# Self-attention with the values as weights: 512 columns of probabilities stream through two 64-column sides of the array, and transposes turn the output

## The chip, the cores and the metric

The kernel runs on one core of one Trainium2 chip. Time is device microseconds (us) of one execution, lower is better. The core has five engines that each work through their own instruction stream: TensorE (PE; its weight loads are shown apart as PEld), VectorE (DVE), ScalarE (ACT), GpSimd (POOL), and SyncE (SP), which issues most DMA transfers. They meet only at semaphores.

## The reference

Four graph layers run one after the other on x (16 batches, 512 nodes, 128 features), each with a residual sum and a layer norm. The change is in the last, a self-attention with four heads of 32 features:

```python
qkv = h @ W
q, k, v = ...                       # per batch and head: 512 x 32
mask = jnp.where(adj == 0, -jnp.inf, 0.0)
scores = jnp.einsum('bhid,bhjd->bhij', q, k) / np.sqrt(HEAD_DIM) + mask
attn = jax.nn.softmax(scores, axis=-1)
out = jnp.einsum('bhij,bhjd->bhid', attn, v)
...
x = _layernorm(x + out)
```

## The kernel before

The whole of x stays on the core (`x_all`). `build` calls the four layers in turn; the last is `self_attention` (L1507). Each engine runs the same list of slots there. A slot t handles one tile: 128 of the 512 keys of one head (`c = t % C`, C = 4), so a head is 4 slots, a batch is 16 (`TILES`), and a loop body is two batches (`BT` = 32 slots). There are 16 batches, so 256 tiles and 64 heads. The order of the work on an engine is just the order in which its `slot` function is written; what differs in time between engines is written as an offset of t.

In slot t the engines do this:

- TensorE: `turned_scores(t)` computes the scores of tile t with the keys on the partitions (L1803) and adds the mask by an identity matmul (L1805). `scores(t + 8)` computes the scores of a tile two heads later the other way round (L1786), only to find each query's lowest masked value. Then `output` for a quarter of a head that lies 5 slots back: four fp32 matmuls (L1816), with 128 x 128 of the probabilities as weights and 33 columns streaming (32 values and a column of ones, which gives the softmax's denominator).
- VectorE: `mask_scores(t + 8)` (L1702) reduces the scores to the row's minimum, and once a head `split_low` (L1708, L1710) splits the four minima in a high and a low part. `low_row` on TensorE (L1793) turns them to a row, `row` on ScalarE (L1668) copies that row into the operand `t_stack` of `turned_scores` of the next head.
- ScalarE: `exponent(t)` (L1641) takes the exponential from the bank of tile t into `prob`.
- VectorE, once a head: the reciprocal of the denominators (L1763) and the product with the output (L1765), into `o_all`. Once a batch GpSimd adds the residual (L1627), VectorE makes the statistics and applies the norm (L122, L126, L147), and SyncE stores.
- Once a batch, in the slots 8, 10, 12 and 14: the projections of a later batch (`v`, `turn_x`, `q`, `k`, lines L96 to L98 and L1828), all through the one bank M, each followed by a copy on ScalarE (L1646, L1653, L1661) and, but for v, a subtraction on VectorE (L1715, L1720).

Banks: two for the scores (S), two for the turned scores (T), two for the outputs (O), one M, and one for the small row (R). TensorE may therefore be two tiles ahead of VectorE's mask and two ahead of ScalarE's exponential:

```python
wait(pe, masked_done, g, t - 2)      # scores
wait(pe, exp_done, g, t - 2)         # turned_scores
```

Of the kernel before, what the change touches and what calls it, by code (L numbers as in the profile page):

```python
# [22 lines left out]
ALU = mybir.AluOpType  # L23
# [1451 lines left out]
BT = BODY * TILES  # L1475
BHD = BODY * HEADS
FAR = 1.5 * 2.0 ** 127

# [28 lines left out]
def self_attention(nc, d, x, out, keep):  # L1507
# [9 lines left out]
    with ExitStack() as ctx:  # L1517
# [25 lines left out]
        s_ready, masked_done, t_ready, exp_done = (count(n, BT) for n in ("s_ready", "masked_done", "t_ready", "exp_done"))  # L1543
        low_hi, low_lo, row_ready, row_done, o_ready, rec_done, o_done = (count(n, BHD) for n in (
            "low_hi", "low_lo", "row_ready", "row_done", "o_ready", "rec_done", "o_done"))
# [3 lines left out]
        TAIL = 14  # L1549

# [28 lines left out]
        def _(sp):  # L1579
# [15 lines left out]
            def slot(g, t, inside):  # L1595
                if t % C == C - 1 and inside(t // C + BHD, C):
                    restack(g, t // C + BHD)
                if t % TILES == 13 and inside((t - 29) // TILES, TILES):
                    n = (t - 29) // TILES
# [8 lines left out]
        def _(pool):  # L1608
# [13 lines left out]
            def slot(g, t, inside):  # L1622
                if t % TILES == 6 and inside((t - 22) // TILES, TILES):
                    n = (t - 22) // TILES
                    wait_apart(pool, o_done, g, HEADS * (n + 1) - 1)
# [10 lines left out]
        def _(act):  # L1636
            def exponent(g, t):
                m, c = t // C, t % C
                wait(act, t_ready, g, t)
                wait(act, o_ready, g, m - 4)  # L1640
                act.activation(prob[:, m % 4, c], ps[:, T + t % 2], ACT.Exp, scale=-1.0).then_inc(exp_done.sem, 1)  # L1641
# [16 lines left out]
            def v_copy(g, n):  # L1658
                wait(act, v_ready, g, n)
                wait(act, o_ready, g, HEADS * (n - 1) - 1)  # L1660
# [9 lines left out]
            def start():  # L1670
                credit(act, exp_done, xt_hi, qk_hi, v_done, row_done)
                act.copy(ident_r[:], ident[:]).then_inc(identity, 1)
# [23 lines left out]
        def _(dve):  # L1696
# [53 lines left out]
            def slot(g, t, inside):  # L1750
                if inside(t + AHEAD):
                    mask_scores(g, t + AHEAD)
                if t % C == 0 and inside(t // C + 1, C):
                    split_low(g, t // C + 1)
                if t % C == 1 and inside((t - 9) // C, C):
                    m = (t - 9) // C
                    j, h = m // HEADS % BODY, m % HEADS
                    if h == 0:
                        wait(dve, norm.summed, g, m // HEADS - 2)
                    bank = ps[:, O + m % 2, 0:C * (DH + 1)].rearrange("p (c d) -> p c d", c=C)  # L1760
                    wait(dve, o_ready, g, m)
                    wait(dve, o_done, g, m - 2)
                    dve.reciprocal(recip[:, m % 2], bank[:, :, DH]).then_inc(rec_done.sem, 1)  # L1763
                    wait(dve, rec_done, g, m)
                    dve.tensor_tensor(o_all[:, j, :, h * DH:(h + 1) * DH], bank[:, :, 0:DH],  # L1765
                                      recip[:, m % 2].unsqueeze(2).to_broadcast([P, C, DH]), ALU.mult
                                      ).then_inc(o_done.sem, 1)
                if t % TILES == 8 and inside((t - 24) // TILES, TILES):
                    norm.dve_stats(dve, g, (t - 24) // TILES)
                if t % TILES == 11 and inside((t - 27) // TILES, TILES):  # L1770
                    n = (t - 27) // TILES
                    norm.dve_apply(dve, g, n, lambda c: batch_of(g, n)[:, :, c].rearrange("p a d -> p (a d)"))
# [6 lines left out]
        def _(pe):  # L1779
# [26 lines left out]

            def output(g, m, q):

                j, h = m // HEADS % BODY, m % HEADS
                if q == 0:  # L1810
                    wait(pe, exp_done, g, C * m + C - 1)
                    wait(pe, o_done, g, m - 2)
                    if h == 0:
# [37 lines left out]
            def start():  # L1851
                credit(pe, s_ready, xt_ready, qk_ready, v_ready, t_ready, o_ready, row_ready)
                pe.wait_ge(identity, 1)
# [93 lines left out]
```

## Time and profile before

| | before |
|---|---|
| median of 3 runs | 1641.64 us (1640.88 to 1641.83) |
| profiled execution, span from first to last instruction | 1639.4 us |
| TensorE busy in it | 1477.5 us (90%) |
| VectorE busy | 896.3 us (55%) |
| ScalarE busy | 576.9 us (35%) |
| GpSimd busy | 282.2 us (17%) |
| DMA queues' share | 11.6% |

The self-attention takes the last part of the span, from the first instruction of L1828 at about 1124.8 us. The profiled execution is one of its own; the page gives its span, which lies 2.2 us under the runs' median.

### The profile page before, as it was taken

How to read it: one execution, taken by the hardware profiler on the slowest of the kernel's cores; microseconds unless marked ns; L12 is line 12 of the kernel's file. 1: busy time of each engine (PE TensorE's matmuls, PEld its weight loads, DVE VectorE, ACT ScalarE, POOL GpSimd, SP SyncE). 2: the span in 40 equal slices, each digit the busy share in tenths (PEclk: the TensorE clock that was granted, in tenths of full speed). 3: DMA queues.
4: the chain of work that ended last, by engine and by line, in shares of the span. 5: the costliest groups of instructions: out<-in, count | busy, mean ns of one | idle time of the engine just before them, and what ended most of it. 6: DMA issues, size and time to landing. Idle time of an engine off the chain costs nothing. (4 is left out here: it accounts for less than half of the span.)

```text
span 1639.4 us, 25733 instructions
## 1 busy us (share of the span) xinstructions
PE 1477.5 (90%) x8096; PEld 1257.9 (77%) x8096; DVE 896.3 (55%) x2586; ACT 576.9 (35%) x1079; POOL 282.2 (17%) x333
## 2 busy tenths in 40 slices
PE   5899999995999899989999919674999999999997
PEld 4688988884768767957966818573799999999997
DVE  6623343434545655665574573594556556556553
ACT  2211202111444354344444404321444444444443
POOL 0054334213100200020010033152011111121001
PEclk9999999997899999999999959875899999999998
DMA  6010000002000000000000020001322222222210
GB/s 165 0 33 20 13 13 26 0 0 83 1 1 1 1 0 0 0 0 0 0 0 1 1 98 1 1 0 39 78 58 66 58 64 61 64 54 66 61 43 14
DMA packets 39354, 48.45 MB, mean 30 GB/s; under 512 B 5495, under 2 KB 23421, under 8 KB 39037
## 3 DMA queue, kind: packets, MB, share of 16 engines
q1 hardware_dynamic: 39292, 47.69, 11.6%
q8 instruction: 32, 0.52, 0.1%
q14 instruction: 30, 0.24, 0.0%
HBM read 18.31 MB, written 4.19 MB: 14 GB/s over the span
## 5 line engine op out<-in xcount | busy, mean ns | idle before, releaser
L1816 PEld LDWEIGHTS t_banks<-t_v,t_prob 128*128 128x128 f32 x2048 | 269.5, 192 | 22.0
L1702 DVE CUSTOM_DVE_ANT_0 t_masked<-t_banks,t_mask 128x512 f32<-128x512 f32 x256 | 176.2, 690 | 136.0 <-PE t_banks L1786 136.0
L1816 PE MATMUL t_banks<-t_v,t_prob 128*128 128x33 f32 x2048 | 250.5, 267 | 0.0
L1641 ACT ACTIVATE t_prob<-t_banks 128x512 f32<-128x512 f32 x256 | 153.1, 598 | 187.1 <-PE t_banks L1805 186.9
L880 ACT ACTIVATE d_gates<-d_banks,d_gate_bias 128x256 f32<-128x256 f32 (+2 forms) x312 | 163.1, 567 | 109.7 <-PE d_banks L98 106.1
L96 PE MATMUL d_banks<-d_h_split,d_wih_split 128*128 128x256 f32 (+2 forms) x312 | 149.5, 479 | 14.4 <-DVE d_h_split L720 10.6
L98 PE MATMUL d_banks<-d_h_split,d_wih_split 128*128 128x256 f32 (+2 forms) x312 | 148.9, 477 | 0.0
L97 PE MATMUL d_banks<-d_h_split,d_wih_split 128*128 128x256 f32 (+2 forms) x312 | 148.8, 477 | 0.0
L1803 PE MATMUL t_banks<-t_stack 98*128 98x512 f32 x256 | 117.3, 458 | 0.4 <-ACT t_stack L1668 0.4
L134 POOL TENSOR_SCALAR ln_var_eps<-ln_mean_var 128x4 f32<-128x4 f32 x48 | 13.0, 271 | 587.2 <-DVE ln_mean_var L126 587.2
L1786 PE MATMUL t_banks<-t_stack 96*128 96x512 f32 x256 | 103.3, 406 | 0.0
L1805 PE MATMUL t_banks<-t_mask_t,t_ident_r 128*128 128x512 f32 x256 | 101.7, 397 | 0.0
L96 PEld LDWEIGHTS d_banks<-d_h_split,d_wih_split 128*128 128x128 f32 x312 | 64.6, 207 | 46.5 <-issue 15.4
L147 DVE TENSOR_SCALAR x_all<-ln_sum,ln_mean_var,ln_rstd 128x128 f32 (+1 forms) x256 | 74.2, 354 | 33.9 <-POOL ln_rstd L139 33.4
L98 PEld LDWEIGHTS d_banks<-d_h_split,d_wih_split 128*128 128x128 f32 x312 | 65.8, 211 | 27.0 <-issue 13.6
L97 PEld LDWEIGHTS d_banks<-d_h_split,d_wih_split 128*128 128x128 f32 x312 | 64.7, 207 | 22.0 <-issue 10.8
L1627 POOL TENSOR_TENSOR ln_sum<-x_all,t_o_all 128x512 f32<-128x512 f32 x16 | 20.5, 1280 | 346.5 <-DVE t_o_all L1765 346.5
L504 ACT CAST base_split<-ps_base 128x512 fp32r<-128x512 f32 x32 | 18.8, 588 | 156.8 <-PE ps_base L98 156.8
L927 DVE SCALAR_TENSOR_TENSOR d_h<-d_gates,d_tc 128x512 f32<-128x512 f32 (+2 forms) x88 | 48.0, 545 | 44.8 <-ACT d_tc L886 44.8
L139 POOL TENSOR_TENSOR ln_rstd<-ln_var_eps,ln_power 128x4 f32<-128x4 f32 x64 | 67.7, 1058 | 11.8 <-POOL ln_var_eps L134 8.9
L98 PE MATMUL ps_z<-g_split,base_split 128*128 128x384 f32 x192 | 64.3, 335 | 0.0
L96 PE MATMUL ps_z<-g_split,base_split 128*128 128x384 f32 x192 | 64.3, 335 | 0.0
(347 smaller groups left out, 3302.9 us busy)
## 6 DMA issues: line engine op xcount, KB each, us to landing
t_stack<-t_qk SPq DMA_DIRECT2D x192, 128.0 KB, 2.4
x_all<-in_x SPq DMA_DIRECT2D x16, 256.0 KB, 5.4
xt<-in_xT SPq DMA_DIRECT2D x16, 256.0 KB, 2.6
out<-x_all SPq DMA_DIRECT2D x16, 256.0 KB, 2.3
s_adjt<-in_adjT SPq DMA_DIRECT2D x1, 1024.0 KB, 5.5
s_adj<-in_adj SPq DMA_DIRECT2D x1, 1024.0 KB, 7.8
d_at<-in_adjT SPq DMA_DIRECT2D x1, 1024.0 KB, 5.3
d_wih<-in_WihT SPq DMA_DIRECT2D x1, 1024.0 KB, 5.1
```

The source lines that it names most:

```text
L96: pe.matmul(out, lhs[0], rhs[0], start=start, stop=False)
L97: pe.matmul(out, lhs[0], rhs[1], start=False, stop=False)
L98: return pe.matmul(out, lhs[1], rhs[0], start=False, stop=stop)
L139: pool.tensor_tensor(self.rstd[:, k, :], self.var_eps[:, k, :], self.power[:], ALU.pow).then_inc(self.rooted.sem, 1)
L147: last = dve.tensor_scalar(out(c), self.sum[:, k, c, :], self.mean_var[:, k, c, 0:1], self.rstd[:, k, c:c + 1], ALU.subtract, ALU.mult)
L880: act.activation(gates[:, k % 2, GATE[gate], 0:columns(k)], ps[:, n % RING, 0:columns(k)], ACT.Tanh, bias=gate_b[:, p - 1, GATE[gate]:GATE ...
L1641: act.activation(prob[:, m % 4, c], ps[:, T + t % 2], ACT.Exp, scale=-1.0).then_inc(exp_done.sem, 1)
L1702: dve.tensor_tensor_reduce(masked[:, t % 2], ps[:, S + t % 2], mask[:, c], 1.0, -BIG, ALU.add, ALU.min, low[:, m % 4, c:c + 1]).then_inc(m ...
L1786: pe.matmul(ps[:, S + t % 2], stack[0:96, j, h, 0, c * P:(c + 1) * P], stack[0:96, j, h, 1], start=True, stop=True).then_inc(s_ready.sem, 1)
L1803: pe.matmul(ps[:, T + t % 2], stack[:, j, h, 1, c * P:(c + 1) * P], stack[:, j, h, 0], start=True, stop=False)
L1805: pe.matmul(ps[:, T + t % 2], ident_r[:], mask_t[:, c], start=False, stop=True).then_inc(t_ready.sem, 1)
L1816: last = pe.matmul(ps[:, O + m % 2, q * (DH + 1):(q + 1) * (DH + 1)], prob[:, m % 4, c, q * P:(q + 1) * P], v_w[:, j, c, h], start=c == 0, ...
```

## The change

The output is now computed the other way round, and for two heads (a pair, `u`) at a time. The values are the weights: 128 keys x 64 columns (32 values, the column of ones, and 31 columns of zeros), and 512 columns of probabilities stream. The even head of a pair stands in the columns 0 to 63 of the array and the odd one in 64 to 127, both writing the same bank O on different partitions. A pair takes two halves of two key tiles each: the first half in the slot `t % 8 == 7`, the second in `t % 8 == 3`. The result lies with the features on the partitions, so ScalarE copies it to SBUF (`o_copy`, one slot after the second half), TensorE turns it back with four fp32 transposes into a bank U (`turn_output`, two slots later), and VectorE takes reciprocal and product for both heads at once in the slot after. The sum, the norm and the store come two slots later than before. `prob` keeps its four heads.

```diff
-        v_w = sb("t_v", [P, BODY, C, HEADS, DH + 1])
+        v_w = sb("t_v", [P, BODY, C, HEADS, SIDE])
-        recip = sb("t_recip", [P, 2, C])
+        recip = sb("t_recip", [P, 2, C, 2])
+        o_t = sb("t_o_t", [P, 2, N])
-        S, T, O, M, R = 0, 2, 4, 6, 7
+        S, T, O, U, M, R = 0, 2, 4, 5, 6, 7
...
-                wait(act, o_ready, g, m - 4)
+                wait(act, o_ready, g, m // 2 - 2)
...
+            def o_copy(g, u):
+
+                wait(act, o_ready, g, u)
+                wait(act, o_turned, g, u - 2)
+                act.copy(o_t[:, u % 2], ps[:, O]).then_inc(o_copied.sem, 1)
...
+                if t % (2 * C) == 4 and inside((t - 12) // (2 * C), 2 * C):
+                    o_copy(g, (t - 12) // (2 * C))
...
                 dve.memset(v_w[:, :, :, :, DH], 1.0)
+                dve.memset(v_w[:, :, :, :, DH + 1:], 0.0)
...
+                if t % (2 * C) == 7 and inside((t - 15) // (2 * C), 2 * C):
+                    u = (t - 15) // (2 * C)
...
+                    dve.reciprocal(recip[:, u % 2], bank[:, :, :, DH]).then_inc(rec_done.sem, 1)
...
-            def output(g, m, q):
+            def output(g, u, half):
 
-                j, h = m // HEADS % BODY, m % HEADS
-                if q == 0:
-                    wait(pe, exp_done, g, C * m + C - 1)
-                    wait(pe, o_done, g, m - 2)
-                    if h == 0:
-                        wait(pe, v_done, g, m // HEADS)
+                j, pair = u // PAIRS % BODY, u % PAIRS
+                wait(pe, exp_done, g, 2 * C * u + C + 2 * half + 1)
+                if half == 0:
+                    wait(pe, o_copied, g, u - 1)
+                    if pair == 0:
+                        wait(pe, v_done, g, u // PAIRS)
+                for c in (2 * half, 2 * half + 1):
+                    for side in range(2):
+                        last = pe.matmul(ps[side * SIDE:(side + 1) * SIDE, O], v_w[:, j, c, 2 * pair + side],
+                                         prob[:, (2 * u + side) % 4, c], start=c == 0, stop=c == C - 1,
+                                         tile_position=(0, side * SIDE))
+                if half == 1:
+                    last.then_inc(o_ready.sem, 1)
+
+            def turn_output(g, u):
+
+                wait(pe, o_copied, g, u)
+                wait(pe, o_done, g, u - 1)
                 for c in range(C):
-                    last = pe.matmul(ps[:, O + m % 2, q * (DH + 1):(q + 1) * (DH + 1)],
-                                     prob[:, m % 4, c, q * P:(q + 1) * P], v_w[:, j, c, h],
-                                     start=c == 0, stop=c == C - 1)
-                if q == C - 1:
-                    last.then_inc(o_ready.sem, 1)
+                    cols = slice(c * P, (c + 1) * P)
+                    last = pe.transpose(ps[:, U, cols], o_t[:, u % 2, cols], ident[:])
+                last.then_inc(o_turned.sem, 1)
...
-                if inside((t - 5) // C, C):
-                    output(g, (t - 5) // C, (t - 5) % C)
+                for phase, half in ((7, 0), (11, 1)):
+                    if t % (2 * C) == phase % (2 * C) and inside((t - phase) // (2 * C), 2 * C):
+                        output(g, (t - phase) // (2 * C), half)
+                if t % (2 * C) == 6 and inside((t - 14) // (2 * C), 2 * C):
+                    turn_output(g, (t - 14) // (2 * C))
```

The first place is TensorE's stream in the middle of the stage, before, from the slot of one small row to the next slots. L1803, L1805 and L1786 are the three score matmuls of a slot, L1816 the output, and L1793 the small row.

```order
L1803 MATMUL t_banks<-t_stack 128x512
L1805 MATMUL t_banks<-t_mask_t,t_ident_r 128x512
L1786 MATMUL t_banks<-t_stack 128x512
L1816 MATMUL t_banks<-t_v,t_prob 128x33 x4
L1793 MATMUL t_banks<-t_ident_r,t_low_split 2x128 x4
L1803 MATMUL t_banks<-t_stack 128x512
L1805 MATMUL t_banks<-t_mask_t,t_ident_r 128x512
L1786 MATMUL t_banks<-t_stack 128x512
L1816 MATMUL t_banks<-t_v,t_prob 128x33 x4
```

In the changed kernel the same engine has this at the same place of a pair. L1818, L1820 and L1801 are the three score matmuls, L1808 the small row, L1844 the transposes, and L1832 a half of the output.

```order
L1818 MATMUL t_banks<-t_stack 128x512
L1820 MATMUL t_banks<-t_mask_t,t_ident_r 128x512
L1801 MATMUL t_banks<-t_stack 128x512
L1808 MATMUL t_banks<-t_ident_r,t_low_split 2x128 x4
L1818 MATMUL t_banks<-t_stack 128x512
L1820 MATMUL t_banks<-t_mask_t,t_ident_r 128x512
L1801 MATMUL t_banks<-t_stack 128x512
L1844 MATMUL t_banks<-ident,t_o_t 128x128 x4
L1818 MATMUL t_banks<-t_stack 128x512
L1820 MATMUL t_banks<-t_mask_t,t_ident_r 128x512
L1801 MATMUL t_banks<-t_stack 128x512
L1832 MATMUL t_banks<-t_prob,t_v 64x512 x4
```

The output, which stood in each slot, has left three of four slots; the fourth has four matmuls of 512 columns, and the small row now follows the score matmuls directly.

The second place is ScalarE in the slots after a second half: L1646 is the exponential, L1673 the new copy of the output, L1679 the copy of the small row, and L63 the arithmetic of the semaphore values.

```order
L1646 ACTIVATE t_prob<-t_banks 128x512
L63 REGISTER_ALU
L1673 COPY t_o_t<-t_banks 128x512
L63 REGISTER_ALU
L1646 ACTIVATE t_prob<-t_banks 128x512
L63 REGISTER_ALU
L1646 ACTIVATE t_prob<-t_banks 128x512
L63 REGISTER_ALU x2
L1679 CAST t_stack<-t_banks 2x512
```

Before, only exponentials and the copy of the small row stood there; the new copy delays the exponential behind it.

## Rows read from the trace of the kernel before

**Rows 1.** The page's summary: busy time of each engine, and TensorE over 40 slices.
```profile
PE 1477.5 (90%) x8096; PEld 1257.9 (77%) x8096; DVE 896.3 (55%) x2586; ACT 576.9 (35%) x1079; POOL 282.2 (17%) x333
...
PE   5899999995999899989999919674999999999997
...
PEclk9999999997899999999999959875899999999998
```

**Rows 2.** Busy time in one stretch: us, then each engine, granted clock, DMA.
```profile
1172.10:1620.00 447.90, 447.90 (x3269) 413.10 (x3267) 261.02 (x939) 207.02 (x359) 57.87 (x67) 1.00 0.25 57
```

**Rows 3.** Timeline of TensorE, one slot: start, length, instruction.
```profile
1400.66 0.40 PE L1786 MATMUL t_banks<-t_stack 96*128 96x512 f32 x1
1400.89 0.97 PE L1816 MATMUL t_banks<-t_v,t_prob 128*128 128x33 f32 x8
1401.70 0.48 PE L1803 MATMUL t_banks<-t_stack 98*128 98x512 f32 x1
1402.02 0.39 PE L1805 MATMUL t_banks<-t_mask_t,t_ident_r 128*128 128x512 f32 x1
1402.25 0.40 PE L1786 MATMUL t_banks<-t_stack 96*128 96x512 f32 x1
```

**Rows 4.** The copy of the values, once a batch, in the loop: durations, first and last start.
```profile
L1661 ACT COPY t_v<-t_banks x15: 586/587/587, 1171.7 to 1588.9; 128x512 f32<-128x512 f32 x15
```

**Rows 5.** The output's loads and matmuls: ns min/median/max, first and last start.
```profile
L1816 PEld LDWEIGHTS t_banks<-t_v,t_prob x2048: 188/192/338, 1164.1 to 1629.9; 128*128 128x128 f32 x187
L1816 PE MATMUL t_banks<-t_v,t_prob x2048: 191/277/403, 1164.3 to 1629.9; 128*128 128x33 f32 x187
```

**Rows 6.** Wide fp32 matmuls of the first stage, same columns.
```profile
L393 PE MATMUL s_ps_w<-s_ck,s_colsum x16: 486/486/488, 61.4 to 66.3; 128*128 128x384 f32 x16
```

**Rows 7.** fp32 transposes, and a load of 64 columns, same columns.
```profile
L388 PE MATMUL s_ps_a<-s_ident,s_pair x16: 272/421/450, 58.2 to 61.3; 128*128 128x128 f32 x16
L1339 PEld LDWEIGHTS e_turn<-ident,e_e_all x2: 109/111/113, 1039.7 to 1039.7; 128*64 128x64 f32 x2
```

**Rows 8.** Timeline of TensorE in the stage's first slots, before and at the first output.
```profile
1161.37 0.40 PE L1786 MATMUL t_banks<-t_stack 96*128 96x512 f32 x1
...
1162.07 0.39 PE L1786 MATMUL t_banks<-t_stack 96*128 96x512 f32 x1
1162.82 0.50 PE L1803 MATMUL t_banks<-t_stack 98*128 98x512 f32 x1 [0.35 <-ACT t_stack L1668]
...
1163.39 0.40 PE L1786 MATMUL t_banks<-t_stack 96*128 96x512 f32 x1
...
1164.34 0.98 PE L1816 MATMUL t_banks<-t_v,t_prob 128*128 128x33 f32 x8
1165.15 0.41 PE L1793 MATMUL t_banks<-t_ident_r,t_low_split 128*2 128x128 f32 x4
1165.39 0.44 PE L1803 MATMUL t_banks<-t_stack 98*128 98x512 f32 x1
```

**Rows 9.** Timeline of VectorE at the same time.
```profile
1163.98 0.69 DVE L1702 CUSTOM_DVE_ANT_0 t_masked<-t_banks,t_mask 128x512 f32<-128x512 f32 x1 [0.62 <-PE t_banks L1786]
...
1164.79 0.17 DVE L1710 TENSOR_TENSOR t_low_split<-t_low,t_low_split 128x4 fp32r<-128x4 f32 x1
```

**Rows 10.** Groups by line: busy us, mean ns, idle before and its releaser.
```profile
L1702 DVE CUSTOM_DVE_ANT_0 t_masked<-t_banks,t_mask 128x512 f32<-128x512 f32 x256 | 176.2, 690 | 136.0 <-PE t_banks L1786 136.0
L1627 POOL TENSOR_TENSOR ln_sum<-x_all,t_o_all 128x512 f32<-128x512 f32 x16 | 20.5, 1280 | 346.5 <-DVE t_o_all L1765 346.5
L1653 ACT CAST t_qk<-t_banks 128x512 fp32r<-128x512 f32 x32 | 18.8, 586 | 37.5 <-PE t_banks L98 37.5
L1765 DVE TENSOR_TENSOR t_o_all<-t_banks,t_recip 128x128 f32<-128x128 f32 x64 | 18.7, 292 | 2.2
L1763 DVE RECIPROCAL t_recip<-t_banks 128x4 f32<-128x4 f32 x64 | 11.4, 178 | 11.2 <-PE t_banks L1816 11.2
```

**Rows 11.** The timeline's end, TensorE's last records and VectorE's last product.
```profile
1623.78 6.55 PE L1816 MATMUL t_banks<-t_v,t_prob 128*128 128x33 f32 x48
...
1630.58 0.29 DVE L1765 TENSOR_TENSOR t_o_all<-t_banks,t_recip 128x128 f32<-128x128 f32 x1
```

**Rows 12.** Groups by line at the stage's start, columns as in rows 10.
```profile
L1828 PE MATMUL t_banks<-t_ident_r,t_x_split 128*128 128x128 f32 x128 | 20.0, 305 | 14.4 <-DVE t_stack L1730 12.6 <-DVE t_qk L1720 1.1 <-issue 0.7
...
L1730 DVE MEMSET t_stack<- 2x4096 f32 x1 | 3.5, 3472 | 0.9 <-issue 0.9
```

More of the change, by code:

```diff
@@ L1476 @@
 BHD = BODY * HEADS
+PAIRS = HEADS // 2
+BP = BODY * PAIRS
+SIDE = P // 2
 FAR = 1.5 * 2.0 ** 127
@@ L1543, in self_attention @@
         s_ready, masked_done, t_ready, exp_done = (count(n, BT) for n in ("s_ready", "masked_done", "t_ready", "exp_done"))
-        low_hi, low_lo, row_ready, row_done, o_ready, rec_done, o_done = (count(n, BHD) for n in (
-            "low_hi", "low_lo", "row_ready", "row_done", "o_ready", "rec_done", "o_done"))
+        low_hi, low_lo, row_ready, row_done = (count(n, BHD) for n in ("low_hi", "low_lo", "row_ready", "row_done"))
+        o_ready, o_copied, o_turned, rec_done, o_done = (count(n, BP) for n in (
+            "o_ready", "o_copied", "o_turned", "rec_done", "o_done"))
         filled, identity, stored = sem("t_filled"), sem("t_identity"), sem("t_stored")
@@ L1548, in self_attention @@
         AHEAD = 2 * C
-        TAIL = 14
+        TAIL = 16
         def run(eng, prologue, slot):
@@ L1597, in slot @@
                     restack(g, t // C + BHD)
-                if t % TILES == 13 and inside((t - 29) // TILES, TILES):
-                    n = (t - 29) // TILES
+                if t % TILES == 15 and inside((t - 31) // TILES, TILES):
+                    n = (t - 31) // TILES
                     wait_apart(sp, norm.normed, g, n)
@@ L1622, in slot @@
             def slot(g, t, inside):
-                if t % TILES == 6 and inside((t - 22) // TILES, TILES):
-                    n = (t - 22) // TILES
-                    wait_apart(pool, o_done, g, HEADS * (n + 1) - 1)
+                if t % TILES == 8 and inside((t - 24) // TILES, TILES):
+                    n = (t - 24) // TILES
+                    wait_apart(pool, o_done, g, PAIRS * (n + 1) - 1)
                     wait_apart(pool, norm.normed, g, n - 2)
@@ L1670, in start @@
             def start():
-                credit(act, exp_done, xt_hi, qk_hi, v_done, row_done)
+                credit(act, exp_done, xt_hi, qk_hi, v_done, row_done, o_copied)
                 act.copy(ident_r[:], ident[:]).then_inc(identity, 1)
@@ L1754, in slot @@
                     split_low(g, t // C + 1)
-                if t % C == 1 and inside((t - 9) // C, C):
-                    m = (t - 9) // C
-                    j, h = m // HEADS % BODY, m % HEADS
-                    if h == 0:
[L1759 to L1766, printed above, removed]
+                if t % (2 * C) == 7 and inside((t - 15) // (2 * C), 2 * C):
+                    u = (t - 15) // (2 * C)
+                    j, pair = u // PAIRS % BODY, u % PAIRS
+                    if pair == 0:
+                        wait(dve, norm.summed, g, u // PAIRS - 2)
+                    bank = ps[:, U].rearrange("p (c x e) -> p c x e", c=C, x=2)
+                    wait(dve, o_turned, g, u)
+                    wait(dve, o_done, g, u - 2)
+                    dve.reciprocal(recip[:, u % 2], bank[:, :, :, DH]).then_inc(rec_done.sem, 1)
+                    wait(dve, rec_done, g, u)
+                    dve.tensor_tensor(o_all[:, j, :, pair * SIDE:(pair + 1) * SIDE].rearrange("p c (x e) -> p c x e", x=2),
+                                      bank[:, :, :, 0:DH],
+                                      recip[:, u % 2].unsqueeze(3).to_broadcast([P, C, 2, DH]), ALU.mult
@@ L1767, in slot @@
                                       ).then_inc(o_done.sem, 1)
[L1768 to L1771, printed above, removed]
+                if t % TILES == 10 and inside((t - 26) // TILES, TILES):
+                    norm.dve_stats(dve, g, (t - 26) // TILES)
+                if t % TILES == 13 and inside((t - 29) // TILES, TILES):
+                    n = (t - 29) // TILES
@@ L1805, in turned_scores @@
                 pe.matmul(ps[:, T + t % 2], ident_r[:], mask_t[:, c], start=False, stop=True).then_inc(t_ready.sem, 1)
-            def output(g, m, q):
-                j, h = m // HEADS % BODY, m % HEADS
-                if q == 0:
-                    wait(pe, exp_done, g, C * m + C - 1)
-                    wait(pe, o_done, g, m - 2)
-                    if h == 0:
-                        wait(pe, v_done, g, m // HEADS)
-                for c in range(C):
-                    last = pe.matmul(ps[:, O + m % 2, q * (DH + 1):(q + 1) * (DH + 1)],
-                                     prob[:, m % 4, c, q * P:(q + 1) * P], v_w[:, j, c, h],
-                                     start=c == 0, stop=c == C - 1)
-                if q == C - 1:
-                    last.then_inc(o_ready.sem, 1)
+            def output(g, u, half):
+                j, pair = u // PAIRS % BODY, u % PAIRS
+                wait(pe, exp_done, g, 2 * C * u + C + 2 * half + 1)
+                if half == 0:
+                    wait(pe, o_copied, g, u - 1)
+                    if pair == 0:
+                        wait(pe, v_done, g, u // PAIRS)
[9 more added lines that the diff above has]
+                wait(pe, o_done, g, u - 1)
+                for c in range(C):
+                    cols = slice(c * P, (c + 1) * P)
+                    last = pe.transpose(ps[:, U, cols], o_t[:, u % 2, cols], ident[:])
+                last.then_inc(o_turned.sem, 1)
             def turn_x(g, n, before=2):
@@ L1851, in start @@
             def start():
-                credit(pe, s_ready, xt_ready, qk_ready, v_ready, t_ready, o_ready, row_ready)
+                credit(pe, s_ready, xt_ready, qk_ready, v_ready, t_ready, o_ready, o_turned, row_ready)
                 pe.wait_ge(identity, 1)
```

2 lines of the change are left out of this document (1 added, 1 removed).

## The prediction

> **What bounds the kernel now.** I read three views in this order. First the page's own summary [rows 1]: TensorE is busy 90% of the span, the last slices are all nines, and the granted clock there is full speed, the 2.4 GHz level. The reader is to see that the last third, which is the stage that the diff touches, has no gap in TensorE at all. Second, the stretch 1172.1 to 1620.0 alone [rows 2]: of 447.90 us TensorE is busy 447.90, VectorE 261.02 and ScalarE 207.02. So in this stage each microsecond taken from TensorE's stream is a microsecond of time, as long as the other two keep up. Third, the timeline of TensorE inside the stage [rows 3]: from one score matmul (L1786) to the next are 1402.25 − 1400.66 = 1.59 us, and 0.81 of them (1400.89 to 1401.70) are the eight records of the output (L1816). Two records are one fp32 matmul, so those are the four matmuls of a slot.
>
> One batch is 16 slots. The copy of the values (L1661) happens once a batch: 15 copies from 1171.7 to 1588.9 [rows 4], 417.2 / 14 = **29.8 us a batch**. By hand: 16 x 1.59 = 25.4, and the rest, 4.4, is the projections, the turning of x and the small rows.
>
> **What is removed.** An output record loads 128 columns of fp32 weights (192 ns) and streams only 33 columns [rows 5]; records follow each other every 0.81 / 8 = 0.101 us. What a slot costs without output is shown by the first slots of the stage, before any output is due [rows 8]: L1786 at 1161.37 and again at 1162.07, **0.70 us**. So the removal is worth 1.59 − 0.70 = 0.89 a slot, 14.2 us a batch, and leaves 29.8 − 14.2 = 15.6.
>
> **What is added on TensorE.** A half of an output is four fp32 matmuls of 512 columns, eight records. The price of such a record: the fp32 matmuls of 384 columns ran 16 records from 61.4 to 66.3, 4.9 / 15 = 0.327 us each [rows 6]. That is 768 columns at 2.4 GHz (0.320) and 7 ns, so an fp32 record streams twice its columns, and one of 512 takes 1024 / 2.4 = 0.427, with the rest **0.43 us**. The weight load is hidden behind a stream this long.
>
> Now the disputed part. If both 64-column sides stream at once, eight records need not take 8 x 0.43. But the program issues both records of one side, then both of the other. The second record of a side needs its side free, and the other side's first is behind it. So the records run as: one alone, then three steps in which two run together, then one alone: 5 x 0.43 = 2.15 us. Each change of side may also expose a weight load of 64 columns. In [rows 7] a 64-column load takes about 0.11 us in all; a load for a waiting 128-column weight holds a matmul up by about 0.08 (the matmul L1803 to L1805 is 0.31 apart in [rows 3], where the pitch is 0.23 to 0.24). For the three later side changes that is 0 to 0.33. No row of this trace shows two matmuls in two sides; the bounds are 1.72 (perfect halving) and 3.44 (no overlap). I take **2.3 us a half**: the order of issue, 2.15, with half of the load's cost. Four halves a batch: 9.2.
>
> Four fp32 transposes a pair: the 16 of L388 ran from 58.2 to 61.3, 3.1 / 15 = 0.207 each [rows 7]. Eight a batch: 1.66.
>
> **What waits appear.** Before, 0.81 us of output in each slot hid every handoff. Now six or seven of eight slots are only 0.70 long. The one that I find uncovered is the small row: VectorE masks the last tile of a head and splits its minima, then TensorE turns them (L1793) one slot later. In the first slots [rows 8, 9], L1786 starts at 1163.39, the mask runs from 1163.98, the split ends at 1164.96: 1.57, with a handoff about 1.63 us. From that L1786 TensorE has its own 0.23 and one bare slot of 0.70 to do, 0.93 in all (the output begins at 1164.34), and the 0.81 of output just hid the rest (L1793 starts at 1165.15). Without it TensorE stands 1.63 − 0.93 = **0.70 us**. It occurs at every fourth slot. In the slot of the value projection (1.3 us) and of the query projection (0.7) it is covered, so two times a batch: 1.4. The other handoff, row copy on ScalarE to the next turned scores (0.35 idle at 1162.82), now has the 2.3 us half between, because the halves stand in the last slot of each head. VectorE can run at most two masks behind the scores; it catches up during the half.
>
> **Off the path.** The copy of 512 columns on ScalarE costs about 586 ns, as L1653 does [rows 10], two a batch on an engine that is busy 46% of the stage (207.02 of 447.90, [rows 2]); there is a slot or more before the transposes need it. VectorE's reciprocal and multiply now run once a pair: before 2 x (178 + 292) = 940 ns; after 0.2 and, for 256 columns, something between the 292 of 128 and the 692 of 512, about 0.43. This saves 0.3 on an engine that is not the bound. The sums on GpSimd and the stores come two slots later, on engines that idle (GpSimd waited 346.5 us in total for L1765, [rows 10]). One new piece is on the path: v_w gets zeros by a memset ahead of the one of L1730, and the stage's first matmul waited 12.6 us for L1730 [rows 12]. That one wrote 4096 elements of a row in 3.47 us; 992 of them (2 x 4 x 4 x 31) are about **0.9 us**, once.
>
> **The end.** Now 7.1 us pass from 1623.78 to the last multiply's end at 1630.87 [rows 11]. After: two halves 4.6, ScalarE copy 0.8, transposes 1.0, VectorE 0.7: 7.1. Nothing.
>
> **The sum.** 15.6 + 9.2 + 1.7 + 1.4 = 27.9 us a batch against 29.8, so −1.94; times 16 batches −31.0, and 0.9 for the memset. The profiled span is 1639.4 and the median of the runs 1641.64, so 2.2 us lie around it and stay. 1641.6 − 30.1 = about **1611 us**. Break-even is a half of 2.3 + 1.94 / 4 = 2.8 us.
>
> **A rule against the change.** In the rows, the small row (L1793) has weights of two columns, and the program places it in a tile of 32 columns, another mode of the array than the full one. It starts 0.81 after the eight output records began (1164.34 to 1165.15), as a full-mode L1803 does in [rows 3], and the next full matmul comes 0.24 later, four records of 0.06: no stall at either border. The Trainium skill, "TensorEngine Tiling (Array Packing)", section Key Properties, says that changing the tiling mode, unlike changing the tile, drains the engine. By the row, the borders cost nothing and the sum is 1611. By a drain, a matmul's 0.395 would replace its pitch of 0.235 at two borders a half: 8 x 0.16 = 1.3 us a batch, 20 us, so 1632. I hold to the row, and keep the drain as a rival, since no side of 64 columns was in it.
>
> The Trainium skill, "TensorE: Matmul & The Clock Gate", section Measured speedup vs the span model, gives 2.38x for three column tiles of 512 columns. As an estimate from that page, two sides would give 1.6x and a half of 2.2 us. No run here shows it so far.
>
> **The rivals.**
> - *No overlap (slower).* fp32 records of the two sides run one after the other. For it: in this trace every record starts only when the one before has streamed; against it: they all use the same columns. A half is 3.44, the batch 32.4, 2.6 more: +42 and the memset, **1684 us**. It decides from 2.8 us a half.
> - *Overlap, with a drain at each border.* **1632 us**, as above.
> - *Handoffs eat the gain.* The halves overlap, but each head stalls as the first slots do: 0.70 for the small row and 0.35 for the row copy [rows 8], in all four heads: 4.2 instead of 1.4. That is 30.7 a batch, +14 and the memset: **1656 us**. For it: the first slots do look so. Against: two of four rows lie behind a projection, and the half itself covers the copy.
> - *Perfect halving.* 1.72 a half, 27.9 − 2.3 = 25.6 a batch: **1574 us**. Against it stands the order of issue.
>
> **Chances.** As forecast 0.42, drain 0.12, perfect 0.04, no overlap 0.32, handoffs 0.10. Faster by over 0.2% (3.3 us, about what a measurement of this kernel can tell from no change) comes from the first three, 0.58; slower from the last two, less a little where they nearly balance, 0.39; the same 0.03. The forecast's own range is 1590 (a half of 2.15 and no waits) to 1625 (2.48 a half). As both signs hold much chance, the range reaches to the serial case: 1590 to 1690.
>
> **What would show it.** Right: in the profile after, two L1832 records overlap in time, and the eight of a half span 2.2 to 2.5 us; copies of the values are 28 us apart; TensorE idles before L1808, released by the split on VectorE, some 0.7 us twice a batch. Wrong: records of 0.59 us that start every 0.43, a half of 3.4 us; or a gap of 0.16 at the borders; or idle time before L1818 and L1801 in light slots, released by ScalarE or VectorE.

## The result, and the profile after

The changed kernel takes 1594.25 us (median of 4 runs, 1593.21 to 1595.12) against 1641.74 us of the kernel before in the same session: ratio 0.9711, 95% interval 0.9697 to 0.9725. That is 47.5 us less. The forecast was 1611 us, so the direction and the kind of gain were right and the gain was half as large again as forecast.

The page of the changed kernel, its first part and TensorE's slices, answers to [rows 1]:

```profile
PE 1410.1 (89%) x6688; PEld 1063.5 (67%) x6688; DVE 892.7 (56%) x2523; ACT 588.7 (37%) x1111; POOL 281.9 (18%) x333
...
PE   5899999996899989989999964967499999999997
...
PEclk9899999998799999999999986977589999999999
```

The nines hide something that a stretch of the stage shows, with the columns of [rows 2]:

```profile
1172.10:1575.00 402.90, 382.82 (x1929) 226.91 (x1927) 256.37 (x877) 217.92 (x388) 58.00 (x67) 1.00 0.27 62
```

TensorE was busy in all of this stage before; now it idles 20 of 403 us. The copies of the values give the batch, as in [rows 4]:

```profile
L1666 ACT COPY t_v<-t_banks x15: 587/587/588, 1171.5 to 1547.1; 128x512 f32<-128x512 f32 x15
```

375.6 / 14 = 26.83 us a batch, against 29.8: 2.97 less, times 16 is 47.5. The whole gain is in this stage; what lies outside its loop, the memset and the end, comes to about a microsecond either way.

The timeline of TensorE for one head of the changed kernel answers to [rows 3] and [rows 8]:

```profile
1400.58 0.40 PE L1801 MATMUL t_banks<-t_stack 96*128 96x512 f32 x1
...
1401.29 0.40 PE L1801 MATMUL t_banks<-t_stack 96*128 96x512 f32 x1
1402.20 0.40 PE L1808 MATMUL t_banks<-t_ident_r,t_low_split 128*2 128x128 f32 x4 [0.51 <-DVE t_low_split L1723]
...
1403.65 0.40 PE L1801 MATMUL t_banks<-t_stack 96*128 96x512 f32 x1
1403.98 1.94 PE L1832 MATMUL t_banks<-t_prob,t_v 128*64 128x512 f32 x8
1405.85 0.50 PE L1818 MATMUL t_banks<-t_stack 98*128 98x512 f32 x1
1406.18 0.39 PE L1820 MATMUL t_banks<-t_mask_t,t_ident_r 128*128 128x512 f32 x1
```

Three things are to be seen. The bare slot is 0.71 us (1400.58 to 1401.29). The small row waits: a matmul after an L1801 normally starts 0.235 later, and here it starts 0.91 later, 0.68 us lost, released by VectorE's split. And the half of the output: eight records from 1403.98 to the next matmul at 1405.85, 1.87 us. Around it are two gaps: it starts 0.33 after its L1801 instead of 0.235, and L1820 comes 0.33 after L1818 instead of 0.235, since L1818's load had not been made ahead (the loads are shown below). Counted from where it should have started (1403.885) to where L1818 would have stood to give that L1820 (1405.945), a half costs 2.06 us: four steps of 0.43, 1.72, and 0.34 for the two borders.

VectorE in front of that small row, from the same stretch:

```profile
1401.17 0.69 DVE L1715 CUSTOM_DVE_ANT_0 t_masked<-t_banks,t_mask 128x512 f32<-128x512 f32 x1 [1.13 <-PE t_banks L1801]
1401.79 0.17 DVE L1721 CAST t_low_split<-t_low 128x4 fp32r<-128x4 f32 x1
1401.98 0.16 DVE L1723 TENSOR_TENSOR t_low_split<-t_low,t_low_split 128x4 fp32r<-128x4 f32 x1
```

The mask at 1401.17 belongs to the scores of 1400.58, the first tile of the next head. The split does not need it: the head's own last tile was masked by 1399.46, and VectorE, done with its other work at 1400.04, waited 1.13 us for that next tile, since `slot` has `mask_scores(t + 8)` ahead of `split_low`. The order of VectorE's work makes the stall. A kernel that splits before that mask was not run.

The weight loads at the same place show that the border is where a load waits. Timeline of PEld:

```profile
1403.42 0.19 PEld L1801 LDWEIGHTS t_banks<-t_stack 96*128 96x128 f32 x1
1403.98 0.20 PEld L1832 LDWEIGHTS t_banks<-t_prob,t_v 128*64 128x64 f32 x4 [0.37 <-ACT t_prob L1646]
1404.46 0.14 PEld L1832 LDWEIGHTS t_banks<-t_prob,t_v 128*64 128x64 f32 x2 [0.29 <-issue]
1404.89 0.14 PEld L1832 LDWEIGHTS t_banks<-t_prob,t_v 128*64 128x64 f32 x2 [0.29 <-issue]
1405.85 0.19 PEld L1818 LDWEIGHTS t_banks<-t_stack 98*128 98x128 f32 x1 [0.81 <-issue]
```

A load normally begins when the matmul before it begins (L1801's matmul is at 1403.65, so L1832's load was due there). Four loads stand at the start and then two every 0.43 us, which fits one for each side and step. The name of the exponential as releaser is not to be believed; the next half of the same trace has "issue" in that place and the same gap.

### The profile page after: what moved, and what is told of

It is laid out like the page before. It is cut to its first block and busy times, and to the rows that moved or that the text cites. A ratio compares the mean times of both kernels' runs of the same rounds, so it can differ in the third digit from the quotient of the medians.

```text
span 1591.4 us, 22948 instructions
## 1 busy us (share of the span) xinstructions
PE 1410.1 (89%) x6688; PEld 1063.5 (67%) x6688; DVE 892.7 (56%) x2523; ACT 588.7 (37%) x1111; POOL 281.9 (18%) x333
## 5 line engine op out<-in xcount | busy, mean ns | idle before, releaser
L1646 ACT ACTIVATE t_prob<-t_banks 128x512 f32<-128x512 f32 x256 | 153.6, 601 | 173.9 <-PE t_banks L1820 171.6
L1832 PE MATMUL t_banks<-t_prob,t_v 128*64 128x512 f32 x512 | 123.8, 605 | 0.0
L1818 PE MATMUL t_banks<-t_stack 98*128 98x512 f32 x256 | 114.9, 449 | 0.5 <-ACT t_stack L1679 0.3
L1801 PE MATMUL t_banks<-t_stack 96*128 96x512 f32 x256 | 104.0, 409 | 0.0
L1820 PE MATMUL t_banks<-t_mask_t,t_ident_r 128*128 128x512 f32 x256 | 102.0, 399 | 0.0
L1818 PEld LDWEIGHTS t_banks<-t_stack 98*128 98x128 f32 x256 | 48.8, 190 | 55.9 <-issue 46.3
L1832 PEld LDWEIGHTS t_banks<-t_prob,t_v 128*64 128x64 f32 x512 | 31.1, 136 | 60.1 <-issue 53.2
L98 PE MATMUL ps_z<-g_split,base_split 128*128 128x384 f32 x192 | 64.3, 335 | 0.0
```

The source lines that it names most:

```text
L98: return pe.matmul(out, lhs[1], rhs[0], start=False, stop=stop)
L1801: pe.matmul(ps[:, S + t % 2], stack[0:96, j, h, 0, c * P:(c + 1) * P], stack[0:96, j, h, 1], start=True, stop=True).then_inc(s_ready.sem, 1)
L1818: pe.matmul(ps[:, T + t % 2], stack[:, j, h, 1, c * P:(c + 1) * P], stack[:, j, h, 0], start=True, stop=False)
L1820: pe.matmul(ps[:, T + t % 2], ident_r[:], mask_t[:, c], start=False, stop=True).then_inc(t_ready.sem, 1)
L1832: last = pe.matmul(ps[side * SIDE:(side + 1) * SIDE, O], v_w[:, j, c, 2 * pair + side], prob[:, (2 * u + side) % 4, c], start=c == 0, stop ...
```

## The experiments

Ratios are to the kernel before on the same chip; the changed kernel's is 0.9711.

**1. Both heads on one side.**

```diff
-                        last = pe.matmul(ps[side * SIDE:(side + 1) * SIDE, O], v_w[:, j, c, 2 * pair + side],
-                                         prob[:, (2 * u + side) % 4, c], start=c == 0, stop=c == C - 1,
-                                         tile_position=(0, side * SIDE))
+                        last = pe.matmul(ps[0:SIDE, O], v_w[:, j, c, 2 * pair + side],
+                                         prob[:, (2 * u + side) % 4, c], start=c + side == 0,
+                                         stop=c + side == C, tile_position=(0, 0))
```

ScalarE copies only the 64 partitions that are written, and one memset more fills the others, so the lines of this run stand one further down.

> Changed kernel, but the odd head's matmuls stand on the same 64 columns as the even head's and add into the same partitions (output of the pair is their sum; the other 64 partitions of the copy are filled with ones once). Theory A, the two sides stream at the same time: with one side a half is eight records of 0.43 us instead of four steps of 0.43, so +1.72 us a half, four halves a batch, 16 batches: +110 us, near 1704 us, and the records start every 0.43 us one by one. Rival, the sides do not share time and the short half has another reason (64-column fp32 records stream once only, not twice): the time stays near 1594 us.

Measured: 1697.26 us, ratio 1.0346 (1.0329 to 1.0364). Against 0.9711 x 1639.2 = 1591.8 for the changed kernel on that chip this is 105 us more, 1.65 a half. Timeline of TensorE:

```profile
1402.18 0.39 PE L1802 MATMUL t_banks<-t_stack 96*128 96x512 f32 x1
1402.50 3.65 PE L1833 MATMUL t_banks<-t_prob,t_v 128*64 128x512 f32 x8
1406.07 0.50 PE L1819 MATMUL t_banks<-t_stack 98*128 98x512 f32 x1
1406.41 0.39 PE L1821 MATMUL t_banks<-t_mask_t,t_ident_r 128*128 128x512 f32 x1
```

The same eight records take 3.57 us to the next matmul instead of 1.87. The sides do stream at once, and without that the change would be 3.5% slower than the kernel before. This is the price of the rival without overlap (1684 us forecast).

**2. The same stream in the full mode.**

```diff
-                        last = pe.matmul(ps[side * SIDE:(side + 1) * SIDE, O], v_w[:, j, c, 2 * pair + side],
-                                         prob[:, (2 * u + side) % 4, c], start=c == 0, stop=c == C - 1,
-                                         tile_position=(0, side * SIDE))
+                        last = pe.matmul(ps[:, O], v_w[:, j, c, 2 * pair:2 * pair + 2],
+                                         prob[:, (2 * u + side) % 4, c], start=c + side == 0,
+                                         stop=c + side == C)
```

> As the kernel with both heads on one side, but in the full mode of the array: weights of 128 columns (both heads' values) for each head's probabilities, summed in one group over all 128 partitions (the output is not the attention's). Streaming is the same eight records of 0.43 us a half. Theory A, changing the tiling mode costs about 0.34 us a half (0.10 going in and 0.24 coming out, loads included): 64 halves less 0.34 each, 22 us below the one-side kernel, near 1682 us, and the load of the first L1832 starts with the matmul before it. Rival, the border is not a matter of the mode (it comes with fp32 against fp32r or with the wait for the exponential): within 4 us of the one-side kernel.

Measured: 1677.82 us, ratio 1.0228 (1.0211 to 1.0245). It is 19.4 us under experiment 1, 19.4 / 64 = **0.30 us a half** for the two changes of mode. Timeline of TensorE:

```profile
1401.55 0.40 PE L1801 MATMUL t_banks<-t_stack 96*128 96x512 f32 x1
1401.79 3.60 PE L1832 MATMUL t_banks<-t_prob,t_v 128*128 128x512 f32 x8
```

and of the loads:

```profile
1401.55 0.43 PEld L1832 LDWEIGHTS t_banks<-t_prob,t_v 128*128 128x128 f32 x2
```

Here the half starts 0.24 after L1801 and its first load starts with L1801's matmul, at 1401.55. The border in the changed kernel is therefore not one of fp32 against fp32r. It comes with the 64-column tiles. This run widens the weights from 64 to 128 columns together with the mode, so the two are not told apart.

**3. One side left out.** The odd heads have no output; copy and memset are as in experiment 1, and so are the line numbers.

```diff
-                    for side in range(2):
+                    for side in range(1):
```

> Changed kernel with the odd heads' output left out (side 0 alone; the other partitions hold ones). Theory A, the second side is free: a half still is four steps of 0.43 us and the same borders, the time stays within 3 us of 1594 us. Rival, the sides slow each other (shared reads of the probabilities or shared issue): clearly less than 1590 us. By the prediction's order of issue (one alone, three together, one alone) a half would shrink from 2.15 to 1.72 us: 27 us less, 1567 us.

Measured: 1595.62 us, ratio 0.9725 (0.9709 to 0.9741), at the upper edge of the changed kernel's interval (0.9697 to 0.9725) so the two are not told apart. Timeline of TensorE:

```profile
1402.37 1.93 PE L1833 MATMUL t_banks<-t_prob,t_v 128*64 128x512 f32 x4
1404.23 0.50 PE L1819 MATMUL t_banks<-t_stack 98*128 98x512 f32 x1
```

Four records take 1.86 us, as eight do. The second head is free to within what this can tell, some 4 us.

**4. Another order of issue.**

```diff
-                for c in (2 * half, 2 * half + 1):
-                    for side in range(2):
+                for side in range(2):
+                    for c in (2 * half, 2 * half + 1):
```

> Changed kernel with the matmuls of a half issued side by side: all four records of side 0, then all four of side 1. Nothing is left out. Theory A, each side works through its own records and a record does not wait for one of the other side: the same four steps, near 1594 us. Rival, matmuls start strictly in the order of issue: three records alone, one step together, three alone, seven steps instead of four, +1.29 us a half, +83 us: 1677 us.

Measured: 1594.96 us, ratio 0.9722 (0.9705 to 0.9738). Timeline of TensorE:

```profile
1401.42 1.94 PE L1832 MATMUL t_banks<-t_prob,t_v 128*64 128x512 f32 x8
1403.29 0.50 PE L1818 MATMUL t_banks<-t_stack 98*128 98x512 f32 x1
```

Four records of one side are issued ahead of the other side's first, and it is still 1.87 us. A record does not wait for earlier ones of the other side.

**5. The small row one slot later.**

```diff
-                if t % C == 1 and inside(t // C + 1, C):
+                if t % C == 2 and inside(t // C + 1, C):
                     low_row(g, t // C + 1)
...
-                if t % C == 2 and inside(t // C + 1, C):
+                if t % C == 3 and inside(t // C + 1, C):
                     row(g, t // C + 1)
```

> Changed kernel with the small row one slot later on TensorE (third slot of a head) and its copy one slot later on ScalarE (fourth slot); same work. Theory A, of the 26.8 us a batch some 1.85 are TensorE standing before the small row (0.68, 0.68 and 0.49 in three of four heads), and the half that follows hides the copy: 1.85 x 16 = 30 us less than the changed kernel, a ratio to the kernel before near 0.953. Rival, the stall only moves (to the next head's turned scores, which wait for the row's copy on ScalarE, or to the masks): less than 8 us gained, ratio 0.967 or more.

Measured: **1569.48 us**, ratio 0.9562 (0.9550 to 0.9574), 24.5 us under the changed kernel. The gain lies between the two forecasts, close to theory A. A stretch of the stage:

```profile
1172.10:1540.00 367.90, 367.90 (x1882) 224.37 (x1881) 244.18 (x851) 210.93 (x377) 55.74 (x64) 1.00 0.30 68
```

TensorE is busy throughout again. It is 5 us short of the 30 that were expected; in PEld's waits some loads are now late for the row's copy on ScalarE (L1679), by less than would empty TensorE. One is seen in its timeline, L1818 at 1413.68 and L1820 0.34 later instead of 0.235; 45 such waits in 375 us, three a batch, at 0.1 us each would be 5 us in 16 batches, an estimate.

**6. Both halves in one block**, with the row later.

```diff
-                for phase, half in ((7, 0), (11, 1)):
-                    if t % (2 * C) == phase % (2 * C) and inside((t - phase) // (2 * C), 2 * C):
-                        output(g, (t - phase) // (2 * C), half)
+                if t % (2 * C) == 3 and inside((t - 11) // (2 * C), 2 * C):
+                    output(g, (t - 11) // (2 * C), 0)
+                    output(g, (t - 11) // (2 * C), 1)
```

> As the kernel with the row later, and both halves of a pair in one block of eight matmuls every eighth slot, so half as many changes of mode. Theory A, a block saves one border pair, 0.34 us, 32 times: 11 us less than the row-later kernel. Rival, the seven bare slots of 0.70 us between two blocks are too short for VectorE's mask (0.69 and its other work) and for ScalarE (exponential 0.60, copies 0.57), which stand idle during the block of 3.8 us: no gain or slower than the row-later kernel.

Measured: 1600.36 us, ratio 0.9753 (0.9739 to 0.9766): 31 us slower than experiment 5. The rival's outcome came, but not by the waits for the mask and the exponential that it named: TensorE waits for the row's copy alone. Timeline and waits of TensorE:

```profile
1403.46 0.39 PE L1801 MATMUL t_banks<-t_stack 96*128 96x512 f32 x1
1404.94 0.50 PE L1818 MATMUL t_banks<-t_stack 98*128 98x512 f32 x1 [1.08 <-ACT t_stack L1679]
```

```profile
PE t_banks L1818 <- ACT t_stack L1679: 30.2, 28, 1.2
```

The head without a block has nothing between the row's copy and the turned scores that need it. A half is worth its place as cover, not only its work.

**7. The same move in the kernel before.**

> The kernel before with the same move of the small row and its copy alone. Theory A, before the change the 0.81 us of output in each slot hid the handoff, so nothing is there to gain: within 0.2% of the kernel before. Rival, the row waited before as well and the move is worth something by itself: over 0.5% faster.

Measured: six runs from 1731.41 to 1870.72 us, median 1790.63. The ratio 1.0627 (1.0565 to 1.0689) is that of the two shortest, 1731.41 and 1756.94; by the median it is 1.09. Both theories missed. Stretches of the traced run (1814.97 us), columns as in [rows 2]:

```profile
1225.00:1235.00 10.00, 9.68 (x72) 8.79 (x71) 4.73 (x18) 4.16 (x7) 1.29 (x1) 1.00 0.18 39
1235.00:1245.00 10.00, 9.77 (x49) 8.95 (x48) 4.43 (x20) 2.95 (x5) 3.07 (x4) 0.65 0.18 41
1245.00:1255.00 10.00, 10.00 (x41) 9.03 (x41) 3.37 (x11) 2.55 (x5) 0.00 (x0) 0.50 0.27 67
...
1272.00:1372.00 100.00, 99.45 (x440) 90.06 (x439) 36.05 (x126) 28.83 (x49) 8.70 (x10) 0.59 0.16 37
1372.00:1472.00 100.00, 99.41 (x436) 90.38 (x436) 35.78 (x126) 27.76 (x48) 8.68 (x10) 0.58 0.16 37
...
1450.00:1460.00 10.00, 10.00 (x44) 9.32 (x44) 4.07 (x13) 2.88 (x5) 0.00 (x0) 0.50 0.27 66
1470.00:1480.00 10.00, 9.77 (x70) 8.87 (x70) 5.26 (x21) 4.16 (x7) 0.49 (x1) 1.00 0.19 41
```

Two costs lie on each other. The first is seen where the clock is full; a stretch of this kernel, and then the same one of the kernel before:

```profile
1472.00:1572.00 100.00, 96.60 (x688) 87.70 (x687) 54.87 (x195) 43.86 (x76) 13.03 (x15) 1.00 0.25 58
```

```profile
1472.00:1572.00 100.00, 100.00 (x732) 92.20 (x730) 59.02 (x211) 46.51 (x82) 12.29 (x15) 1.00 0.27 62
```

688 matmuls instead of 732, because the row's copy now comes late for the next turned scores. The second is TensorE's granted clock: it drops from the 2.4 to the 1.2 GHz level after 1235 and is there for most of the time until about 1463, in stretches of some 45 to 80 us with returns between them (1325 to 1335 is wholly at 1.00). In the low stretches TensorE is busy without a gap. All six runs have a lower mean granted clock, from 0.82 to 0.90 where the kernel before has 0.94, so the share of low time differs, and with it the times.

**8. Fewer narrow matmuls and more gaps.** The kernel of 7 with one of the four output matmuls of each slot, and reciprocals of ones.

```diff
-                for c in range(C):
+                for c in range(1):
...
-                                     start=c == 0, stop=c == C - 1)
+                                     start=True, stop=True)
...
-                    dve.reciprocal(recip[:, m % 2], bank[:, :, DH]).then_inc(rec_done.sem, 1)
+                    dve.reciprocal(recip[:, m % 2], v_w[:, j, :, h, DH]).then_inc(rec_done.sem, 1)
```

> The kernel before with the small row later, and of each four output matmuls (33 columns) only the first; the reciprocals are taken of the ones instead of the sums, so the output is not the attention's. In the kernel before with the row later, TensorE's granted clock fell to the 1.2 GHz level for long stretches although it was busy 98% of the time around the fall. Theory A, that comes with the narrow output matmuls filling half of each slot: with a quarter of them the clock stays at full speed although TensorE idles much more (about 1 us a head before the turned scores); a slot is about 1.0 us and the batch about 24 us, near 1550 us. Rival, the idle gaps before the turned scores lower the clock by themselves: the granted clock shows stretches at the low level here too.

Measured: 1545.6 us, ratio 0.9418 (0.9403 to 0.9433). Two stretches:

```profile
1172.00:1272.00 100.00, 85.46 (x498) 73.23 (x498) 69.43 (x250) 55.58 (x96) 15.85 (x19) 0.95 0.32 72
1272.00:1372.00 100.00, 84.26 (x508) 71.98 (x508) 73.84 (x264) 58.81 (x102) 18.78 (x22) 1.00 0.35 79
```

In the second TensorE idles 16%, and the clock stays at the 2.4 GHz level, as it does from 1182 on; in 7 TensorE idled 3% around the first fall. The 0.95 of the first stretch is a fall too: from 1168 to about 1181 the granted clock was 0.50, and from 1160 to 1166, before it, TensorE had idled 1.9 of 6 us. So the rival's sign came once, at the stage's start, and never again, and theory A is not shown whole. What is shown is that this stream keeps the upper level with more idle time than the one of experiment 7 had when it fell. The kernel before has the same narrow matmuls as experiment 7 without its gaps, and its mean from 1172 to 1620 is 1.00 ([rows 2]). What decides is open.

**9. Transposes twice.**

```diff
-                for c in range(C):
+                for c in (*range(C), *range(C)):
```

> Changed kernel with each of the four transposes of a pair issued twice (same result). Theory A, one costs 0.09 us at full clock (four take 0.36 from 1409.03 to 1409.39 in the changed kernel's trace): 0.36 x 32 = 11.5 us more, ratio to the kernel before near 0.978. Rival, the 0.207 us of the prediction: 26.5 us more, ratio 0.987.

Measured: 1607.25 us, ratio 0.9795 (0.9779 to 0.9810): 13.8 us more than the changed kernel, / 128 = 0.11 us a transpose. The timeline of the doubled ones:

```profile
1409.72 1.04 PE L1844 MATMUL t_banks<-ident,t_o_t 128*128 128x128 f32 x8
1410.52 0.48 PE L1818 MATMUL t_banks<-t_stack 98*128 98x512 f32 x1
```

Eight take 0.80, where four took 0.36; the 0.207 of the prediction is out.

**10. Quarters.** One key tile of a pair in every second slot.

```diff
-                wait(pe, exp_done, g, 2 * C * u + C + 2 * half + 1)
+                wait(pe, exp_done, g, 2 * C * u + C + half)
...
-                for c in (2 * half, 2 * half + 1):
+                for c in (half,):
...
-                if half == 1:
+                if half == C - 1:
...
-                for phase, half in ((7, 0), (11, 1)):
+                for phase, half in ((5, 0), (7, 1), (9, 2), (11, 3)):
```

> Changed kernel with a pair's output in four quarters of one key tile each (two matmuls, four records) in every second slot, the small row where the change has it. Nothing is left out. Theory A, two more blocks a pair cost two more borders of 0.30 us, 1.2 us a batch, and the quarter in the row's own slot hides the handoff that costs 1.85 us a batch: 0.65 us a batch less, 10 us under the changed kernel, ratio near 0.965. Rival, the borders are dearer when blocks are short, or the output now waits for exponentials: same as the changed kernel or slower.

Measured: 1588.29 us, ratio 0.9677 (0.9663 to 0.9691): 5.6 us under the changed kernel, of the 10 that were expected. Timeline of TensorE:

```profile
1402.55 0.40 PE L1801 MATMUL t_banks<-t_stack 96*128 96x512 f32 x1
1403.16 1.08 PE L1832 MATMUL t_banks<-t_prob,t_v 128*64 128x512 f32 x4 [0.21 <-ACT t_o_t L1673]
1404.17 0.40 PE L1808 MATMUL t_banks<-t_ident_r,t_low_split 128*2 128x128 f32 x4
```

The small row now follows the quarter without a gap, as in [rows 8] for the kernel before. Part of the missing gain went to the first quarter of a pair, which waits for the copy of the pair before (0.61 after its L1801 instead of 0.33). Such a wait occurs 15 times between 1172 and 1540, so at 0.28 us each it is about 4 us, an estimate.

## Why the prediction was right, and where it was off

- **The bound** and the price of what is removed (29.8 − 14.2 = 15.6 us a batch) held: the bare slots of the changed kernel are 0.70 to 0.71.
- **The record of 0.43 us** and its two passes held (loads every 0.43, experiment 1).
- **The overlap** was the likeliest case and is shown by experiments 1 and 3. **The order of issue** was the step that failed: "the second record of a side needs its side free, and the other side's first is behind it", hence five steps. The runs showed four, whatever the order (experiment 4). Each side works through its own records. The 0.15 for exposed loads of a side was not seen either: the four steps of a half follow each other every 0.43.
- **The borders** were taken as free, by the row of the small weights. They cost 0.30 (experiments 1 against 2) to 0.34 us a half (trace). The drain rival had them at 0.32. The Trainium skill, "TensorEngine Tiling (Array Packing)", section Key Properties, says that a change of the tiling mode drains TensorE; for the 64-column tiles the trace agrees, with 0.34 us a half. The row that I had set against it does not carry over. It took the small row for a matmul in another mode, but L1793 is given no `tile_position`, and the trace shows only its two columns of weights, so it may have run in the full mode and have had no border at all. So the case that came true is one that I had listed in two parts: perfect halving (0.04) with the drain (0.12). A half is 1.72 + 0.34 = 2.06 instead of 2.3: 0.24 x 4 x 16 = 15 us of the extra gain, from two errors of opposite sign. Added up, the prices of the two rivals give 1574 + 20 = 1594, the measured time; that it fits so well is luck, since the transposes (+12.5), the stall (−7) and the unexplained rest (−4) nearly cancel.
- **The transposes** were mis-sized. The row with 0.207 us [rows 7] was taken in a stretch whose granted clock was 0.54; at full clock one is 0.09 to 0.11. With 0.08 for the slower load behind them, four cost 0.44 and not 0.83: 0.39 x 2 x 16 = 12.5 us more gain. The clock of the row that a price comes from has to be read with it: the stretch of L393 was at full clock, that of L388 was not.

These two stretches of the kernel before, L388 first, columns as in [rows 2]:

```profile
57.50:61.50 4.00, 3.29 (x17) 3.33 (x18) 3.72 (x12) 1.63 (x3) 0.00 (x0) 0.54 0.00 0
61.40:66.40 5.00, 5.00 (x19) 3.01 (x17) 3.02 (x6) 0.81 (x2) 0.00 (x0) 1.00 0.00 0
```

- **The small row's stall** held in place and size (0.70 forecast, 0.68 measured), but it occurs in three heads of a batch, not two. Behind the query projection it is still 0.49 (an L1808 at 1422.26, 0.73 after its L1801), where I had it covered. VectorE's L1721 takes 0.68 us there instead of 0.17, and that is the difference: in the batch where it took 0.17 at this place (1502.48), L1808 followed 0.24 after its L1801. Why it is longer is not shown. The stall is 0.45 a batch more than forecast, 7 us less gain. And the chain was read wrong in one link: what stands before the split is the mask of the next head's first tile, not that of the head's last, in [rows 9] as well as after the change.
- **The memset** took 885 ns, as forecast (0.9).
- **The end** was forecast at 7.1 us as before. From the last halves (1577.22) to the end of the last product (1582.92) are 5.7, the two halves being 3.6 and not 4.6.
- **The range.** Its lower bound, "1590 (a half of 2.15 and no waits)", is not what the terms give: 15.6 + 8.6 + 1.7 = 25.9 a batch is 1580, and with the waits it is 1602. The measured time lies under what the forecast's own terms give with the waits that did occur.
- **The sum** with the measured terms: 15.6 + 4 x 2.06 + 0.88 + 1.85 = 26.57 us a batch, measured 26.83. The 0.26 left, 4 us in all, is not pinned down. From the forecast 30.1: + 15 + 12.5 − 7 − 4 = 46.6, measured 47.5.
- **Handoffs eat the gain** was half right as a mechanism: the stall that stands costs 24.5 us, shown by experiment 5, but the row's copy was covered by the half, as argued: TensorE's waits for it in the changed kernel come to 0.3 us. Experiment 6, where the row is also a slot later, takes that cover away in every second head and is 31 us longer.

## What to carry to other kernels

When few columns stream under a 128-column fp32 weight load, turn the product round: the small operand as weights, 512 columns streaming, and two heads side by side. The second side was free here, but each visit to the 64-column tiles cost 0.3 us, so visits should be few. When a long piece of work is taken out of every slot, look for the handoffs that it hid and move them by a slot in the same edit (or, not tried here, let VectorE split before the next head's mask): the move was worth another 24.5 us here, while it was harmful in the kernel that still had its cover elsewhere. Read a price together with the granted clock of its stretch.

## What the runs showed of the hardware that was not expected

- Matmuls of two column sides start independently: with four records of side 0 issued ahead of the first of side 1, eight still took 1.87 us, and one side alone took 1.86.
- TensorE's granted clock fell from the 2.4 to the 1.2 GHz level, and was there for most of about 220 us, in a stream that was busy 97% before the fall and 100% in the low stretches (experiment 7). With fewer narrow matmuls and 16% idle time it fell once, for some 13 us at the stage's start, and then stayed at the upper level (experiment 8), as it did in the changed kernel with 5%. Which property of the stream decides was not separated.
- The two-column fp32r weights of the small row left no gap beyond 0.05 us (L1808 at 1414.99, 0.24 after its L1801; the next matmul 0.24 later, and the one behind it 0.29 later instead of 0.235), while the 64-column fp32 tiles cost 0.30. No tile position is given for the small row, so this is not shown to be a change of mode without a price.
